# An encoder layer with cross-attention: the prologue's zeroing of k's stacks, split of Wk and first q stacks moved

## The chip, the cores and the metric

The kernel runs on one core of one Trainium2 chip. The metric is device time in microseconds (us); the kernel before takes 1766.06 us, the median of three runs (1765.77 to 1766.79). The engines are TensorE (PE; PEld is its weight load), VectorE (DVE), ScalarE (ACT), GpSimd (POOL) and SyncE (SP), which here only issues DMAs ("SPq" is its sequencer).

## The reference

One transformer layer on 128 sequences of 128 tokens with 256 features, in float32. Queries come from `x`, keys and values from `ctx_1024`; 16 heads of 16; the mask is strict, and the first query's attention is set to zero.

```python
q = (query @ Wq + bq).reshape(b, s, N_HEADS, D_K).transpose(0, 2, 1, 3)
k = (key @ Wk + bk)...; v = (values @ Wv + bv)...
scores = jnp.einsum('bhqd,bhkd->bhqk', q, k) / jnp.sqrt(jnp.float32(D_K))
scores = jnp.where(j < i + mask, scores, NEG_INF)
attn = jax.nn.softmax(scores, axis=-1)
attn = attn.at[:, :, 0, :].set(0.0)
attn_out = einsum('bhqk,bhkd->bhqd', attn, v)... @ Wo + bo
x = layer_norm(query + attn_out, ln1_g, ln1_b)
ffn = jax.nn.relu(x @ W1 + b1) @ W2 + b2
out = layer_norm(x + ffn, ln2_g, ln2_b)
```

## The kernel before

The 128 sequences go in 64 groups of two (256 tokens). Every product in float32 is made of three products of a "hi" and a "lo" part: ACT writes the hi part (a rounding copy out of PSUM), DVE writes the lo part (the rest). Weights are split in the same way by DVE, in `split_weight(i)`: for Wq (`i` = 0) a scaling of the raw weight in place (L637), then for each weight a rounding copy (L647, CAST) and a subtraction (L651).

Each engine runs its own list of instructions, written out by hand as `iteration(it)`; semaphores alone connect the engines, and within an engine nothing overtakes. One iteration works on several groups at different stages: the scores of group `it`, the projections of group `it+1`, the loads of group `it+2` or `it+3`, the feed-forward part of groups `it-2` and `it-3`. The first iterations are the prologue; what stands ahead of the loop (loads, weight splits, constants, zeroing) is done once.

For the scores of one group, q and k have to lie in "stacks" on 96 partitions, three parts (hi, hi, lo against hi, lo, hi) of 32 rows each:

- `q_stack` is filled by twelve DMAs from SBUF to SBUF, six for each half `i` of the heads (`stack_q`, L228 to L235). They wait for `taken["q"]`, that is for DVE's lo parts of q (`q_lo`).
- `k_stack` is filled by way of DRAM: `spill_k` (L237) stores the hi part of k (after ACT's `k_hi`), then the lo part (after DVE's `k_lo`), and `stack_k` (L246) loads four and two DMAs of 128 KB from there, each after its spill has landed.
- Half of `k_stack` must be zero. POOL zeroes both buffers of it once (L872, 96 x 4096 each), directly behind the mask, and then both `v_sb` (L874); `stack_k(0, ...)` waits for both (`s_kzero`).

SP issues all DMAs, in this order: Wq, x and ctx of group 0, Wk, five small columns, Wv, Wo, W1, nine broadcast rows; then `iteration`: in the iteration at -3 `stack_q(0, 0)` (six DMAs) and the first spill of k, in the iteration at -2 the loads of group 1's ctx and x, the second spill, the six loads into `k_stack`, W2 (four loads), `stack_q(0, 1)` (six DMAs), and `stack_q(1, 0)`.

DVE in the prologue: the split of Wq; the lo parts of group 0's ctx and x (`c_lo`, `x_lo`); behind `x_lo(0)` the scaling of q's bias by a quarter (`scale_bq`, L656, a 128 x 2 instruction) and the split of Wk; then `q_lo(0)`, `k_lo(0)`, and the splits of Wv, Wo and W1. ACT's `q_hi(0)` and `k_hi(0)` wait for that scaling (`s_wscaled`, 2). PE's q projection waits for the split of Wq and for `x_lo`, the k projection for the split of Wk and `c_lo`. Behind k's projection of group 0 PE folds an offset through W1 (L363).

The scores of a unit (`scores(g, m)`, L434) wait for `s_qstack[0]` and all of `k_stack` at m = 0, and for `s_qstack[1]` at m = 1. On PE, q's projection of the next group stands between the two. `q_hi(1)` may overwrite q only when all twelve DMAs of group 0 have landed.

Of the kernel before, what the change touches and what calls it, by code (L numbers as in the profile page):

```python
# [15 lines left out]
KC = D // P  # L16
# [10 lines left out]
QPART = (0, 0, 1)  # L27
# [14 lines left out]
def exists(g):  # L42

    return 0 <= g < NG
# [8 lines left out]
def encoder_layer(nc, x, ctx_in, Wq, bq, Wk, bk, Wv, bv, Wo, bo, ln1_g, ln1_b, W1, b1, W2, b2, ln2_g, ln2_b, out):  # L53
    ctx = ExitStack()
    with ctx:
# [46 lines left out]
        qT = sb("qT", [P, 2, KC, GT], F32R)  # L102
        kT = sb("kT", [P, 2, KC, GT], F32R)

        q_stack = [sb(f"q_stack{i}", [PARTS * 32, 4, KC, GT], F32R) for i in range(2)]
# [29 lines left out]
        taken = {n: sem(f"{n}_taken") for n in BANK}  # L135
# [51 lines left out]
        def f32(ap):  # L187

            return ap.bitcast(F32)
# [18 lines left out]
        @block.sync  # L208
        def _(sp):
            def load_x(g):  # L210
                if exists(g):
                    need(sp, full["xT"], g)
                    sp.dma_start(x_tok[:], x_v[g]).then_inc(s_x, 16)

            def load_c(g):
                if exists(g):
                    need(sp, full["cT"], g)
                    sp.dma_start(c_tok[:], c_v[g]).then_inc(s_c, 16)

            def next_x(g):  # L220
                if g > 0:
                    load_x(g)

            def next_c(g):
                if g > 0:
                    load_c(g)

            def stack_q(g, i):  # L228
                if exists(g):
                    sp.wait_ge(taken["q"], KC * (g + 1))  # L230
                    need(sp, s_scores, (g - 1) * UNITS)
                    for s, half in enumerate(QPART):
                        for j in (2 * i, 2 * i + 1):
                            sp.dma_start(f32(q_stack[g % 2][32 * s:32 * s + 32, j]),  # L234
                                         f32(qT[32 * j:32 * j + 32, half])).then_inc(s_qstack[i], 16)  # L235

            def spill_k(g, part):  # L237
                if exists(g):
                    if part == 0:
                        sp.wait_ge(s_hi["k"], KC * (g + 1))  # L240
                    else:
                        sp.wait_ge(taken["k"], KC * (g + 1))
                    need(sp, s_kstack, 16 * 2 * PARTS * (g - 1))
                    sp.dma_start(k_dram[g % 2, part].rearrange("c p t -> p c t"), f32(kT[:, part])).then_inc(s_kspill[part], 16)

            def stack_k(g, part):  # L246
                if exists(g):
                    sp.wait_ge(s_kspill[part], 16 * (g + 1))
                    need(sp, s_scores, (g - 1) * UNITS)
                    if g == 0:  # L250
                        sp.wait_ge(s_kzero, 2)
                    for s, half in enumerate(KPART):
                        if half == part:
                            for e in range(2):
                                sp.dma_start(f32(k_stack[g % 2][32 * s + DK * e:32 * s + DK * (e + 1), :, e, :]),
                                             k_rows[g % 2, part, e]).then_inc(s_kstack, 16)
                    if g == 0 and part == 1:
                        load_weight(5)

            def load_residual(g):  # L260
                if exists(g):
                    need(sp, taken["wo"], g)
                    sp.dma_start(x_res[:], x_v[g]).then_inc(s_xres, 16)

            def store(g):
                if exists(g):
                    sp.wait_ge(s_o, g + 1)
                    sp.dma_start(out_v[g], o_tok[:]).then_inc(s_out, 16)

            def load_weight(i):  # L270
                dram_v = WEIGHTS[i][0].rearrange("(c p) n -> p c n", p=P)
                for raw, c, n in RAW[i]:
                    sp.dma_start(raw, dram_v[:, c:c + n, :]).then_inc(s_w[i], 16)

            def iteration(it):
                next_c(it + 3)
                next_x(it + 3)
                spill_k(it + 2, 1)
                stack_k(it + 2, 0)
                stack_k(it + 2, 1)  # L280
                stack_q(it + 2, 1)
                load_residual(it + 1)
                store(it - 2)
                stack_q(it + 3, 0)
                spill_k(it + 3, 0)

            load_weight(0)
            load_x(0)
            load_c(0)
            load_weight(1)  # L290
            for dram, tile in COLS:
                sp.dma_start(tile[:], dram.rearrange("(c p) -> p c", p=P), allow_slow_non_contiguous=True).then_inc(s_wc, 16)
            for i in range(2, 5):
                load_weight(i)
            for dram, tile in ROWS:
                sp.dma_start(tile, dram.rearrange("(a n) -> a n", a=1).broadcast_to([P, D])).then_inc(s_wr, 16)
            for it in ITERATIONS:
                iteration(it)
            sp.wait_ge(s_out, 16 * NG)
# [215 lines left out]
        def _(act):  # L515
# [40 lines left out]
            def projection_hi(g, name, dst, bias):  # L556
                act.wait_ge(full[name], g + 1)
                if g == 0:
                    act.wait_ge(s_wc, 16 * len(COLS))
                    act.wait_ge(s_wscaled, 2)  # L560
                for c in range(KC):
                    nc.scalar.activation(dst[:, 0, c, :], ps_dense[BANK[name]][:, c * GT:(c + 1) * GT],  # L562
                                         ACT.Identity, bias=bias[:, c:c + 1]).then_inc(s_hi[name], 1)

            def q_hi(g):
                if exists(g):
                    for i in range(2):
                        need(act, s_qstack[i], 16 * 2 * PARTS * g)
                    projection_hi(g, "q", qT, bq_col)

            def k_hi(g):
                if exists(g):
                    for part in range(2):
                        need(act, s_kspill[part], 16 * g)
                    projection_hi(g, "k", kT, bk_col)

            def h_hi(g, n):
                if exists(g):
# [50 lines left out]
        def _(dve):  # L629
# [27 lines left out]
                dve.wait_ge(s_wscaled, 2)  # L657

            split_weight(0)

            def reciprocals(g, m):
                if exists(g):
# [19 lines left out]
            def x_lo(g):  # L682
                if exists(g):
                    take_lo("xT", xT, g)
                    if g == 0:
                        scale_bq()
                        split_weight(1)

            def c_lo(g):
                if exists(g):  # L690
# [170 lines left out]
        def _(pool):  # L861
# [6 lines left out]

            nc.gpsimd.affine_select(out=mask[:], in_=mask[:], compare_op=ALU.is_gt, fill=MASKED, base=0,
                                    pattern=[[-1, P]], channel_multiplier=1).then_inc(s_const, 1)  # L870
            for tile in k_stack:
                nc.gpsimd.memset(f32(tile[:]), 0.0).then_inc(s_kzero, 1)  # L872
            for tile in v_sb:
# [113 lines left out]
```

## Time and profile before

| | |
|---|---|
| median of three runs | 1766.06 us |
| profiled execution, its own time | 1769.79 us |
| its span | 1768.0 us |
| PE busy | 1690.4 us, 96% |
| DVE busy | 1529.6 us, 87% |
| ACT busy | 1418.4 us, 80% |
| POOL busy | 1362.2 us, 77% |
| mean granted clock of TensorE | 0.987 of full speed |

The span runs from the first to the last instruction of the program in the profile; the execution's own time is 1.8 us longer. Busy shares are means over the whole span: PE's share in forty slices is 4, 7 and then 9 tenths or more up to the last slice, so that the prologue, about the first 80 us, is where engines still wait for one another. Times in the rows are counted from the start of the span.

### The profile page before, as it was taken

The numbers are of one execution on the slowest core, as the hardware profiler recorded it, in microseconds if no ns is written. First come the engines' busy times: TensorE is split into PE (matmuls) and PEld (weight loads), VectorE is DVE, ScalarE is ACT, GpSimd is POOL, SyncE is SP. The second block draws the span as 40 slices with busy tenths as digits, with TensorE's granted clock in tenths as the row PEclk, the third lists the DMA queues.
The fourth block names the chain that finished last, engine by engine and source line by source line (L and its number), as shares of the span: only waits on it lengthen the run. The fifth ranks groups of instructions, "written<-read, shape, count | busy, mean of one in ns | idle before, by whom it ended". The sixth has DMA issues, their size and how long they took to land.

```text
span 1768.0 us, 54149 instructions
## 1 busy us (share of the span) xinstructions
PE 1690.4 (96%) x17184; PEld 1651.3 (93%) x17184; DVE 1529.6 (87%) x6744; ACT 1418.4 (80%) x5633; POOL 1362.2 (77%) x1230
## 2 busy tenths in 40 slices
PE   4799999999999999999999999999999999999997
PEld 4699999999999999999999999999999999999996
DVE  6688888888888888888888888888888888888885
ACT  2788888888888888888888888888888888888882
POOL 2477887887887887887887787787777777777886
PEclk8799999999999999999999999999999999999999
DMA  6664464564564564554554564564664663554530
GB/s 173 128 130 117 110 136 116 109 136 115 111 136 114 111 138 111 113 132 117 114 131 112 119 133 107 122 132 106 124 132 106 124 131 106 125 130 106 127 67 25
DMA packets 202619, 209.09 MB, mean 118 GB/s; under 512 B 26976, under 2 KB 177504, under 8 KB 202336
## 3 DMA queue, kind: packets, MB, share of 16 engines
q1 hardware_dynamic: 202336, 205.63, 51.5%
q8 instruction: 140, 2.29, 0.6%
q14 instruction: 143, 1.17, 0.3%
HBM read 104.87 MB, written 50.33 MB: 88 GB/s over the span
## 4 chain that ended last, share of the span: by engine, by line
PE 79%; DVE 15%; DMA 2%; POOL 2%; SPq 1%; issue 1%; POOLq 0%; ACT 0%; DVEq 0%; ACTq 0%
PE ps_dense L340 30%; PE ps_dense L350 20%; PE ps_probsT L455 11%; DVE u L770 8%; PE ps_att L469 6%; PE ps_scores L445 6%; PE ps_dense L323 5%; DVE ps_scores L670 3%; DVE cT L678 2%; DVE negmax L670 1%; SPq L234 1%; DMA k_stack<-k_spill 1%; POOL hT L890 1%; DMA k_spill<-kT 1%; DVE probs L637 0%
## 5 line engine op out<-in xcount | busy, mean ns | idle before, releaser
L524 ACT ACTIVATE probs<-ps_scores,negmax 128x128 f32<-128x128 f32 x2048 | 731.2, 391 | 13.0 <-DVE negmax L670 12.7
L882 POOL TENSOR_TENSOR probs<-probs,recip 128x512 f32<-128x512 f32 x512 | 537.3, 1050 | 251.0 <-DVE recip L664 251.0
L670 DVE CUSTOM_DVE_ANT_0 ps_scores<-ps_scores,mask 128x128 f32<-128x128 f32 x2048 | 531.1, 321 | 151.0 <-PE ps_scores L445 148.8
L524 ACT ACTIVATION_READ_ACCUMULATOR probs<-ps_scores,negmax 128x1 f32 x2048 | 475.4, 232 | 0.0
L890 POOL TENSOR_TENSOR hT<-h_f,hT 128x512 fp32r<-128x512 f32 x256 | 331.8, 1296 | 124.6 <-DVE h_f L740 124.6
L340 PE MATMUL ps_dense<-zT,w 128*128 128x256 f32 x3072 | 419.4, 286 | 2.1 <-DVE h_f L740 2.0
L350 PE MATMUL ps_dense<-w,hT 128*128 128x256 f32 x3072 | 417.2, 285 | 0.6 <-POOL hT L890 0.4
L340 PEld LDWEIGHTS ps_dense<-zT,w 128*128 128x128 f32 x3072 | 383.1, 189 | 14.9 <-issue 14.7
L350 PEld LDWEIGHTS ps_dense<-w,hT 128*128 128x128 f32 x3072 | 382.4, 189 | 0.9 <-issue 0.9
L536 ACT ACTIVATE probsT<-ps_probsT 128x508 f32<-128x508 f32 x512 | 318.1, 622 | 0.8 <-PE ps_probsT L455 0.8
L455 PE MATMUL ps_probsT<-ident,probs 128*128 128x128 f32 x2048 | 308.6, 274 | 0.1
L670 DVE DVE_READ_ACCUMULATOR2_ANT negmax<- 128x1 f32 x2048 | 287.3, 140 | 0.0
L584 ACT ACTIVATE hT<-ps_dense,b_col 128x256 fp32r<-128x256 f32 x512 | 215.4, 477 | 72.5 <-PE ps_dense L340 72.5
L740 DVE TENSOR_SCALAR h_f<-ps_dense,b_col 128x256 f32<-128x256 f32 x512 | 223.6, 478 | 38.3 <-ACT hT L584 35.9
L445 PE MATMUL ps_scores<-k_stack,q_stack 96*128 96x256 f32 x1024 | 235.4, 312 | 15.7 <-DMA k_stack<-k_spill 11.7
L770 DVE TENSOR_SCALAR u<-u,mv,rstd 128x256 f32<-128x256 f32 x256 | 242.9, 989 | 2.1 <-POOL rstd L924 1.3
L455 PEld LDWEIGHTS ps_probsT<-ident,probs 128*128 128x128 f32 x2048 | 237.6, 140 | 0.7 <-issue 0.7
L445 PEld LDWEIGHTS ps_scores<-k_stack,q_stack 96*128 96x128 f32 x1024 | 157.2, 192 | 17.9 <-issue 12.6
L469 PE MATMUL ps_att<-probsT,v_sb 128*32 128x128 f32 x4096 | 125.1, 274 | 0.0
L469 PEld LDWEIGHTS ps_att<-probsT,v_sb 128*32 128x32 f32 x4096 | 107.9, 110 | 8.7
L340 PE MATMUL ps_dense<-xT,wq 128*128 128x256 f32 x768 | 109.6, 295 | 4.9 <-DVE xT L678 4.9
L562 ACT ACTIVATE kT<-ps_dense,bk_col 128x256 fp32r<-128x256 f32 x128 | 53.7, 470 | 65.1 <-PE ps_dense L340 65.1
(74 smaller groups left out, 2301.5 us busy)
## 6 DMA issues: line engine op xcount, KB each, us to landing
q_stack<-qT SPq DMA_DIRECT2D x768, 64.0 KB, 2.4
k_stack<-k_spill SPq DMA_DIRECT2D x384, 128.0 KB, 4.6
k_spill<-kT SPq DMA_DIRECT2D x128, 256.0 KB, 3.4
x_tok<-in_x_dram SPq DMA_DIRECT2D x64, 256.0 KB, 3.2
c_tok<-in_ctx_dram SPq DMA_DIRECT2D x64, 256.0 KB, 3.0
x_res<-in_x_dram SPq DMA_DIRECT2D x64, 256.0 KB, 3.2
out_dram<-o_tok SPq DMA_DIRECT2D x64, 256.0 KB, 2.1
probsT<-in_L_xattn_W_dram SPq DMA_DIRECT2D x1, 1024.0 KB, 7.9
```

The source lines that it names most:

```text
L340: last = nc.tensor.matmul(ps_dense[BANK[name]][:, i * GT:(i + 1) * GT], w[:, a, kc, ch * P:(ch + 1) * P], acts[:, c, kc, :], start=(n == 0 ...
L350: last = nc.tensor.matmul(ps_dense[BANK[name]][:, b * D:(b + 1) * D], acts[:, a, kc, b * S:(b + 1) * S], w[:, c, kc, :], start=(starts and ...
L445: last = nc.tensor.matmul(bank[:, 2 * i:2 * i + 2, :], q_stack[g % 2][:, j, c, b * S:(b + 1) * S], k_stack[g % 2][:, 4 * c + j, :, b * S:( ...
L455: last = nc.tensor.transpose(ps_probsT[m % 2][:, i, :], probs[:, m % 4, i, :], ident[:])
L469: last = nc.tensor.matmul(ps_att[32 * j:32 * j + 32, (c * GB + b) * S:(c * GB + b + 1) * S], v_sb[g % 2][:, b, 4 * c + j, e:e + 2, :], pro ...
L524: last = nc.scalar.activation(probs[:, m % 4, i, :], ps_scores[m % 2][:, i, :], ACT.Exp, bias=negmax[:, m % 4, i:i + 1], scale=-1.0, accum ...
L536: nc.scalar.activation(probsT[:, (g * UNITS + m) % NPT, :, 1:S], ps_probsT[m % 2][:, :, 1:S], ACT.Copy).then_inc(s_pTsb, 1)
L670: last = nc.vector.tensor_tensor_reduce(ps_scores[m % 2][:, i, :], ps_scores[m % 2][:, i, :], mask[:], -1.0, -MASKED, ALU.add, ALU.min, ac ...
L740: last = nc.vector.tensor_scalar(h_f32[:, n % 2, i, :], ps_dense[BANK[f"f1_{n}"]][:, i * GT:(i + 1) * GT], b1_col[:, 2 * n + i:2 * n + i + ...
L770: nc.vector.tensor_scalar(u[:, b, :], u[:, b, :], mv[:, n, b, 0:1], rstd[:, n, b:b + 1], ALU.subtract, ALU.mult).then_inc(s_z, 1)
L882: nc.gpsimd.tensor_tensor(probs[:, m % 4], probs[:, m % 4], recip[:, m % 4, :].unsqueeze(2).broadcast_to([P, 4, S]), ALU.mult)\
L890: nc.gpsimd.tensor_tensor(hT[:, 1, 2 * n:2 * n + 2, :], h_f32[:, n % 2], f32(hT[:, 0, 2 * n:2 * n + 2, :]), ALU.subtract).then_inc(s_hlo[n ...
```

## The change

Four edits. (1) POOL waits for `s_wlo` = 2, the splits of Wq and Wk, before it zeroes `k_stack` and then `v_sb`. (2) DVE splits Wk directly behind Wq, no longer behind `scale_bq`. (3) The twelve DMAs of `q_stack` of group 0 are issued by ACT, directly behind `k_hi(0)` and after a wait for `taken["q"]`; SP leaves out `stack_q(0, 0)` and `stack_q(0, 1)`. (4) `stack_k` of group 0 waits for the first `k_stack` alone, that of group 1 for the second.

```diff
@@ stack_q (SP)
-                if exists(g):
+                if exists(g) and g > 0:
                     sp.wait_ge(taken["q"], KC * (g + 1))
@@ stack_k (SP)
-                    if g == 0:
-                        sp.wait_ge(s_kzero, 2)
+                    if g < 2:
+                        sp.wait_ge(s_kzero, g + 1)
@@ ACT
+            def stack_q0():
+                act.wait_ge(taken["q"], KC)
+                for i in range(2):
+                    for s, half in enumerate(QPART):
+                        for j in (2 * i, 2 * i + 1):
+                            act.dma_start(f32(q_stack[0][32 * s:32 * s + 32, j]),
+                                          f32(qT[32 * j:32 * j + 32, half])).then_inc(s_qstack[i], 16)
+
...
                     projection_hi(g, "k", kT, bk_col)
+                    if g == 0:
+                        stack_q0()
@@ DVE
             split_weight(0)
+            split_weight(1)
...
                     take_lo("xT", xT, g)
                     if g == 0:
                         scale_bq()
-                        split_weight(1)
@@ POOL
+            pool.wait_ge(s_wlo, 2)
             for tile in k_stack:
                 nc.gpsimd.memset(f32(tile[:]), 0.0).then_inc(s_kzero, 1)
```

On DVE, at the start of the program, before the change (`probs` holds the raw weights here; rows give the line, the operation, what is written and read, and its shape):

```order
L637 TENSOR_SCALAR probs<-probs 128x512
L647 CAST wq<-probs 128x512
L651 TENSOR_TENSOR wq<-probs,wq 128x512
L678 TENSOR_TENSOR cT<-ps_dense,cT 128x512
L678 TENSOR_TENSOR xT<-ps_dense,xT 128x512
L656 TENSOR_SCALAR bq_col<-bq_col 128x2
L647 CAST wk<-probs 128x512
L651 TENSOR_TENSOR wk<-probs,wk 128x512
L700 SCALAR_TENSOR_TENSOR qT<-ps_dense,bq_col,qT 128x256 x2
```

The same place on DVE with the change (its line numbers are ten or eleven higher):

```order
L647 TENSOR_SCALAR probs<-probs 128x512
L657 CAST wq<-probs 128x512
L661 TENSOR_TENSOR wq<-probs,wq 128x512
L657 CAST wk<-probs 128x512
L661 TENSOR_TENSOR wk<-probs,wk 128x512
L689 TENSOR_TENSOR cT<-ps_dense,cT 128x512
L689 TENSOR_TENSOR xT<-ps_dense,xT 128x512
L666 TENSOR_SCALAR bq_col<-bq_col 128x2
L710 SCALAR_TENSOR_TENSOR qT<-ps_dense,bq_col,qT 128x256 x2
```

The two instructions that split Wk moved ahead of the lo parts of ctx and x; the scaling of the bias now comes last of these, behind the point at which POOL is let go.

On SP, behind the last broadcast row, before the change:

```order
L296 DMA be_row<-in_L_xattn_ln_b_dram 128x256
L234 DMA q_stack<-qT 32x512 x6
L244 DMA k_spill<-kT 128x2x256
L218 DMA c_tok<-in_ctx_dram 128x2x256
L213 DMA x_tok<-in_x_dram 128x2x256
L244 DMA k_spill<-kT 128x2x256
L255 DMA k_stack<-k_spill 16x8x256 x6
L273 DMA u<-in_L_xattn_W_dram 128x2x256 x2
L273 DMA y_b<-in_L_xattn_W_dram 128x2x256
L273 DMA o_tok<-in_L_xattn_W_dram 128x2x256
L234 DMA q_stack<-qT 32x512 x12
```

The same place on SP with the change (`u`, `y_b` and `o_tok` receive W2):

```order
L296 DMA be_row<-in_L_xattn_ln_b_dram 128x256
L244 DMA k_spill<-kT 128x2x256
L218 DMA c_tok<-in_ctx_dram 128x2x256
L213 DMA x_tok<-in_x_dram 128x2x256
L244 DMA k_spill<-kT 128x2x256
L255 DMA k_stack<-k_spill 16x8x256 x6
L273 DMA u<-in_L_xattn_W_dram 128x2x256 x2
L273 DMA y_b<-in_L_xattn_W_dram 128x2x256
L273 DMA o_tok<-in_L_xattn_W_dram 128x2x256
L234 DMA q_stack<-qT 32x512 x6
```

Six DMAs are gone from ahead of the first spill of k, and of the twelve behind W2 only group 1's six are left; the twelve of group 0 stand on ACT, between `k_hi(0)` and `c_hi(1)`.

## Rows read from the trace of the kernel before

**Rows 1.** Chain that ended last, prologue: start us, us, what.

```profile
12.97 2.91 PE ps_dense L340 x12
...
21.48 0.58 SPq L244
...
23.18 3.69 DMA k_spill<-kT
...
32.82 3.95 DMA q_stack<-qT
36.82 0.52 PE ps_scores L445 x2
```

**Rows 2.** Waits of PE, whole span: us in total, times, longest.

```profile
PE ps_scores L445 <- DMA k_stack<-k_spill: 11.7, 3, 5.5
...
PE ps_scores L445 <- DMA q_stack<-qT: 0.8, 1, 0.8
```

**Rows 3.** Timeline, first 15 us: start us, us, what [idle before <-releaser].

```profile
1.84 6.96 POOL L872 MEMSET k_stack<- 96x4096 f32 x2
2.24 0.47 SPq L273 DMA_DIRECT2D probs<-in_L_xattn_Wk_dram  x1
...
3.72 6.71 DVE L637 TENSOR_SCALAR probs<-probs 128x512 f32<-128x512 f32 x1 [3.72 <-DMA probs<-in_L_xattn_Wq_dram]
...
4.28 1.22 SPq L292 DMA_DIRECT2D g_col<-in_L_xattn_ln_g_dram  x1
...
8.74 1.41 POOL L874 MEMSET v_sb<- 128x768 f32 x2
...
12.93 0.43 DVE L647 CAST wk<-probs 128x512 fp32r<-128x512 f32 x1
```

**Rows 4.** Line L764, whole span: duration ns min/median/max, first and last start.

```profile
L764 DVE TENSOR_SCALAR var_eps<-mv x128: 168/173/1189, 76.7 to 1761.1; 128x2 f32<-128x2 f32 x128
```

**Rows 5.** Timeline near 1736 us, where the longest of these stands.

```profile
1736.49 1.27 POOL L890 TENSOR_TENSOR hT<-h_f,hT 128x512 fp32r<-128x512 f32 x1 [1.50 <-DVE h_f L740]
1736.60 1.19 DVE L764 TENSOR_SCALAR var_eps<-mv 128x2 f32<-128x2 f32 x1
```

**Rows 6.** DMA issues: KB each, median us from issue to landing (Wk).

```profile
probs<-in_L_xattn_Wk_dram SPq DMA_DIRECT2D x1, 256.0 KB, 4.6
```

**Rows 7.** Timeline, 17 to 34 us.

```profile
17.46 0.84 ACT L562 ACTIVATE kT<-ps_dense,bk_col 128x256 fp32r<-128x256 f32 x2 [0.72 <-PE ps_dense L340]
17.68 3.76 SPq L234 DMA_DIRECT2D q_stack<-qT  x6
18.33 0.88 DVE L700 SCALAR_TENSOR_TENSOR kT<-ps_dense,bk_col,kT 128x256 fp32r<-128x256 f32 x2 [0.68 <-ACT kT L562]
...
26.41 0.60 ACT L541 ACTIVATE cT<-ps_dense 128x512 fp32r<-128x512 f32 x1 [8.11 <-PE ps_dense L323]
...
27.90 0.69 DVE L678 TENSOR_TENSOR xT<-ps_dense,xT 128x512 fp32r<-128x512 f32 x1
...
32.71 0.76 PE L445 MATMUL ps_scores<-k_stack,q_stack 96*128 96x256 f32 x2 [5.48 <-DMA k_stack<-k_spill]
...
33.27 2.76 PE L340 MATMUL ps_dense<-xT,wq 128*128 128x256 f32 x12
```

**Rows 8.** Windows: stretch, us, busy of PE, PEld, DVE, ACT, POOL, PEclk, DMA share, GB/s.

```profile
18.00:20.00 2.00, 2.00 (x18) 2.00 (x18) 1.63 (x4) 0.30 (x1) 0.00 (x0) 0.87 0.59 183
20.00:22.00 2.00, 2.00 (x10) 1.97 (x10) 1.30 (x3) 0.00 (x0) 0.00 (x0) 0.50 0.40 98
22.00:24.00 2.00, 0.06 (x1) 0.00 (x0) 1.80 (x4) 0.00 (x0) 0.00 (x0) 0.50 0.66 200
24.00:26.00 2.00, 0.74 (x4) 0.74 (x5) 1.97 (x2) 0.00 (x0) 0.00 (x0) 0.50 1.07 352
26.00:32.00 6.00, 1.23 (x6) 0.83 (x4) 2.50 (x4) 1.19 (x2) 0.00 (x0) 0.50 1.14 158
...
36.00:40.00 4.00, 2.19 (x17) 1.95 (x16) 2.65 (x18) 2.50 (x12) 0.64 (x1) 0.93 0.00 0
```

## The prediction

> **What bounds the kernel now.** I read the page first, then the chain of waits, then the waits of PE, then the timeline and the DMA windows of the prologue. PE is busy for 96% of the span, so nothing that this change touches can shorten the steady part; what it can do is let the steady part begin earlier. The change is confined to the first 40 us, and the question is how much earlier group 0's scores run, and whether that shift reaches the end.
>
> The chain of the prologue [rows 1] runs through q's projection of group 0 (12.97 to 15.88), then through SP's issues: the first spill of k at 21.48, the second spill, 23.18 to its landing at 26.87, further issues, and the last `q_stack` transfer, issued at 32.82 and landed at 36.77, on which unit 1's scores start at 36.82. PE's waits [rows 2] say the same: 11.7 us in three waits for `k_stack`, and 0.8 us in one for `q_stack`. The first of the three ends at 32.71 [rows 7], where group 0's scores begin. So two waits end last: k's way through DRAM for unit 0, q's DMAs behind it on SP for unit 1. Behind unit 1 stand q's lo part, SP's issues for group 1 and the next wait for `k_stack`; all of it hangs on this chain, and the DMA engines are empty between 36 and 40 us [rows 8], so no transfer is left over that could hold the following group at a fixed time. A shift of unit 1's scores is therefore carried on, one for one.
>
> **The change, part by part.**
>
> *The split of Wq.* The scaling of Wq starts at 3.72, as its DMA lands, and takes 6.71 us; the same engine rounds as many elements in 0.43 us [rows 3]. Beside it stand POOL's four memsets, 1.84 to 10.15 in one piece, and it ends 0.28 us behind the last. DVE was held off until POOL was through all four, not only through the one that was running at 3.72. With POOL waiting, I take 0.45 us: 4.2. Rounding (0.43) and subtraction (0.69, the same size as in [rows 7]) end at 5.4.
>
> *The split of Wk behind it.* Wk is issued at 2.24 [rows 3] and lands 4.6 us later [rows 6], at 6.8. Rounding and subtraction: 8.1. The lo parts of ctx and x, 0.69 us each, now end at about 9.5 in place of 12.8, so q's projection runs from 9.6 to 12.5 (2.91 [rows 1]) and k's, taken as no longer, ends by 15.4.
>
> *The zeroing.* POOL starts at 8.1 and needs what it needed before, 10.15 − 1.84 = 8.3 us: until 16.4. `k_stack` is ready long before the first load into it, so the wait itself costs nothing, and POOL has nothing else to do before the first scores. But behind the waiting zeroing comes the scaling of q's bias, which DVE reaches at about 9.5. Is so small an instruction (128 x 2) held as Wq's scaling was? Line L764 has the same form: 173 ns as a median, 1189 at most [rows 4], and that longest one starts while POOL works and ends 30 ns behind it [rows 5]. So I expect it to be held to the end of the four memsets, 16.4, with only 0.2 us of its own. Everything that waits for it (ACT's hi parts of q and k, and DVE's lo parts behind it on its queue) starts there: q's hi part 16.5 to 17.3, k's 17.3 to 18.2 (0.84 each), q's lo part to 18.2, k's to 19.1 (0.88). Before, k's hi part ended at 18.30 and its lo part at 19.21 [rows 7]. The 3.3 us that PE gains on the projections are lost again here: these edits alone are worth about 0.1 us.
>
> *The SP queue.* This is where the gain is. Before, the first spill could be issued only behind six q transfers (17.68 to 21.44 [rows 7]), at 21.48. Now it goes at 18.2: 3.2 us earlier, and with it the loads of group 1, the second spill (k's lo part at 19.1 is in time) and `k_stack`'s six loads. Were nothing else in the way, `k_stack` would land, and group 0's scores start, 3.2 us earlier.
>
> *The transfers themselves.* The twelve q transfers now run on ACT's queue from 18.2 on, one per 0.63 us if ACT issues as SP does (3.76 / 6 [rows 7]), up to 25.8, beside the spills and the loads that `k_stack` waits for. Alone, they took a share of 0.40 between 20 and 22 us [rows 8], so 0.25 us of all engines each, 3.0 us for twelve. Between 22 and 24 us, with the spill and the load of ctx alone, the share is 0.66, so there is room; from 24 us on it is above 1, so there is none. Shifted by 3.2 us, the full stretch begins at 20.8. Bounds: none of the twelve delays the spills and `k_stack` (0), or all do (3.0). The first four run in the room; of the next four, beside the end of the loads at 352 GB/s, I count all (1.0); of the last four, beside `k_stack`'s own loads, half (0.5), since the engines move only 158 GB/s there [rows 8] at a share above 1 and so wait for something that is not their own rate. Taken: 1.5 us. Group 0's scores start 3.2 − 1.5 = 1.7 us earlier, at 31.0.
>
> The Trainium skill states, in "DMA: Bandwidth & Descriptors", section "Issuing engines are not separate DMA queues", that transfers from any issuing engine run on the same 16 DMA engines and that a second issuer only saves issue time; taken at its word for the whole stretch, that is the bound of 3.0, and the sum would be 1.0 us in place of 2.5. No run here shows yet two issuers at once.
>
> *Unit 1's wait.* q's projection for group 1 ends at 36.03 [rows 7], unit 1's scores wait until 36.82. With all twelve q transfers landed by about 28.5, this 0.8 us goes. What is late next there is q's projection itself, and it waits for nothing new: x's lo part of group 1 ended at 28.59 before [rows 7] and hangs on ACT, which is free for it at 25.8, against 26.41 before. ACT's 7.6 us of issues lie in the 8.11 us in which it was idle [rows 7]; that cover has 0.6 us left.
>
> Sum: 1.7 + 0.8 = 2.5 us. Against the profiled execution, 1769.8 becomes 1767.3; its own time is 3.7 us above the median of the runs, and its span 1.9; against the median, 1766.06 − 2.5 = **1763.6 us**.
>
> **Rivals.**
>
> *1. The bias is not held so long.* If DVE gets its turn at the end of the memset that is running (8.1 + 3.5 = 11.6), or so small an instruction is not held, q's hi part starts at 12.5 with the projection, and k's spill is issued up to 3 us earlier still. The gain of that is between 0 and 3, since the DMA engines are then at a share of 0.59 with the broadcast rows [rows 8]; I take 1.4, which gives 1762.2. For it: most of L764 takes 173 ns. Against it: [rows 4, 5], and Wq's scaling, which passed the ends of three memsets without getting its turn [rows 3]. In the Trainium skill, "SBUF — State Buffer", section "Who interferes with whom", the pair of ports that both engines share is held by one instruction for its length and the other blocks until that one finishes; the trace agrees that it blocks, not that one instruction's length is the end of it.
>
> *2. ACT issues more slowly than SP: slower.* ACT's hi part of ctx for group 1 stands behind the twelve issues, and q's projection comes 2.2 us behind that one's start (26.41 to 28.59). For unit 1's scores to come no later than 36.82, ACT must be through by 36.82 − 2.76 − 2.2 = 31.9, so at 1.1 us per issue the gain is gone, and each 0.1 us more costs 1.2 us. SP's slow issues took 1.22 us [rows 3]; at that price, with 0.04 between them, ACT ends at 33.3 and the kernel is 1.4 us slower, 1767.5; at 1.45 it is past 1769.6. Against it: SP's issues of this very shape take 0.63.
>
> *3. The gain is swallowed.* Group 0's scores come earlier, but a later wait, of group 1's `k_stack` above all, ends where it ended: 1766. Against it stand the empty DMA engines at 36 to 40 us; for it, that 11.7 us of waits for `k_stack` shows how much else hangs on SP.
>
> **How the numbers follow.** Forecast, with its own bounds of 1.0 to 4.0 us (all or none of the q transfers in the way, 1765.1 to 1762.1): 0.66. Rival 1: 0.19. Rival 2: 0.06. Rival 3: 0.09. The likeliest is the forecast, 1763.6. The range takes its bounds, the better half of rival 1 at the low end and rival 3 at the high end: 1761.7 to 1766.0. What can be told from no change is 0.2%, 3.5 us: below 1762.5 is faster, above 1769.6 slower. Faster: two thirds of rival 1 (0.12) and the end of the forecast with under 0.5 us of delay (0.10), 0.22. Slower: the dear end of rival 2 and what I have not seen, 0.05. Same: 0.73.
>
> **What would show it.** In the changed kernel's profile: Wq's scaling at about 0.45 us; POOL's zeroing from 8.1 to 16.4; the bias's scaling from 9.5 to 16.4, with q's hi part behind it; the first spill at 18.2 in place of 21.48; twelve issues on ACT at 0.63 us, the last before 26; group 0's scores between 29.5 and 32.5; no wait for `q_stack` between units 0 and 1. The prediction is wrong if the bias's scaling is short, if ACT's issues are past 1 us, or if the 2.5 us at unit 1 are not found at the end.

## The result, and the profile after

The changed kernel takes 1763.75 us (median of 22 runs, 1762.15 to 1767.34); the kernel before, run beside it, takes 1766.94 us (22 runs, 1764.46 to 1770.44). The ratio is 0.9983, with a 95% interval of 0.9977 to 0.9990: 3.0 us less, between 1.8 and 4.1. The prediction gave 1763.6 us and a gain of 2.5 us. The time came out as forecast, but two of the steps behind it did not: they were wrong in opposite directions and nearly cancelled, so that the agreement is in part luck.

The page of the changed kernel, span and busy times:

```profile
span 1761.7 us, 54151 instructions
...
PE 1688.8 (96%) x17184; PEld 1649.7 (94%) x17184; DVE 1525.3 (87%) x6744; ACT 1418.2 (81%) x5633; POOL 1362.3 (77%) x1230
```

This span is 6.3 us shorter than the profiled one of before, twice what the medians say. The profiled execution of before was 2.9 us above the median of the 22 runs beside the changed kernel, and this one 0.3 below its own; what of the difference between two profiles belongs to the change has to be read in the prologue, unit by unit. The timeline of the changed kernel there (start us, us, engine, line, what, count [idle before <-releaser]):

```profile
3.80 0.43 DVE L647 TENSOR_SCALAR probs<-probs 128x512 f32<-128x512 f32 x1 [3.80 <-DMA probs<-in_L_xattn_Wq_dram]
...
8.07 6.98 POOL L883 MEMSET k_stack<- 96x4096 f32 x2 [6.17 <-DVE wk L661]
...
9.45 2.15 DVE L666 TENSOR_SCALAR bq_col<-bq_col 128x2 f32<-128x2 f32 x1
9.68 2.90 PE L340 MATMUL ps_dense<-xT,wq 128*128 128x256 f32 x12 [1.50 <-DVE xT L689]
...
12.61 0.84 ACT L562 ACTIVATE qT<-ps_dense,bq_col 128x256 fp32r<-128x256 f32 x2 [3.80 <-PE ps_dense L340]
...
14.66 0.60 ACTq L570 DMA_DIRECT2D q_stack<-qT  x1
15.30 7.54 ACTq L570 DMA_DIRECT2D q_stack<-qT  x11
15.52 0.38 SPq L244 DMA_DIRECT2D k_spill<-kT  x1
...
17.45 1.16 SPq L244 DMA_DIRECT2D k_spill<-kT  x1
...
31.27 0.76 PE L445 MATMUL ps_scores<-k_stack,q_stack 96*128 96x256 f32 x2 [4.82 <-DMA k_stack<-k_spill]
...
34.37 0.90 PE L445 MATMUL ps_scores<-k_stack,q_stack 96*128 96x256 f32 x4
```

Wq's scaling takes 0.43 us, not 6.71 [rows 3]; the bias's scaling takes 2.15 us, and ends at 11.60, half-way through the two zeroings of `k_stack` that run from 8.07 to 15.05; q's hi part then waits for its projection and for nothing else. The first spill is issued at 15.52 (21.48 before [rows 1]), 6 us earlier, but group 0's scores begin at 31.27 (32.71 [rows 7]), only 1.4 us earlier. Unit 1's begin at 34.37 in place of 36.82 [rows 1], with no wait for `q_stack` ahead of them: 2.45 us.

Where the other 4.5 us of unit 0 went is in the DMA view (what, issuer, count, KB each, us from issue to landing), in narrow windows on the last broadcast row (issued at 12.82) and on the first spill (15.52):

```profile
be_row<-in_L_xattn_ln_b_dram SPq DMA_DIRECT2D x1, 128.0 KB, 8.3
...
k_spill<-kT SPq DMA_DIRECT2D x1, 256.0 KB, 6.6
```

The last row lands at 12.82 + 8.3 = 21.1, and the spill, which is queued behind it, at 15.52 + 6.6 = 22.1. In the kernel before the last row, issued at 12.53, had landed at 20.1 when the spill was issued at 21.48, and the spill took 2.4 us:

```profile
be_row<-in_L_xattn_ln_b_dram SPq DMA_DIRECT2D x1, 128.0 KB, 7.6
...
k_spill<-kT SPq DMA_DIRECT2D x1, 256.0 KB, 2.4
```

So the issue moved by 6.0 us and the landing by 1.7 (23.9 to 22.1). The windows of the changed kernel show that the engines are occupied at that time (stretch, us, busy of PE, PEld, DVE, ACT, POOL, PEclk, DMA share, GB/s):

```profile
18.00:20.00 2.00, 2.00 (x11) 2.00 (x11) 0.53 (x1) 0.00 (x0) 0.00 (x0) 0.50 0.72 255
20.00:22.00 2.00, 1.40 (x7) 1.32 (x7) 0.49 (x2) 0.00 (x0) 0.00 (x0) 0.50 1.10 343
22.00:24.00 2.00, 0.21 (x1) 0.21 (x2) 1.97 (x3) 0.00 (x0) 0.00 (x0) 0.50 1.09 331
24.00:26.00 2.00, 1.57 (x7) 1.18 (x7) 1.97 (x2) 0.60 (x1) 0.00 (x0) 0.50 1.12 226
26.00:31.00 5.00, 0.45 (x3) 0.04 (x1) 1.82 (x4) 0.60 (x1) 0.00 (x0) 0.50 1.04 219
```

The stretch with a share above 1 begins at 20 us and lasts to the end of `k_stack`'s loads; in [rows 8] it began at 24. The chain that ended last (start us, us, what) is the same chain, with the second spill in it more than twice as long (3.69 before [rows 1]):

```profile
17.45 8.99 DMA k_spill<-kT
26.46 0.30 SPq L255
26.80 4.33 DMA k_stack<-k_spill
31.27 0.76 PE ps_scores L445 x2
32.03 2.50 PE ps_dense L340 x12
34.53 0.25 PE ps_scores L445 x2
```

It lands at 26.46, where it landed at 26.87 before [rows 1]. PE's waits (us in total, times, longest) fall from 11.7 to 10.3 us for `k_stack`, and the row for `q_stack` [rows 2] is gone:

```profile
PE ps_scores L445 <- DMA k_stack<-k_spill: 10.3, 3, 4.8
```

### The profile page after: what moved, and what is told of

The parts are those of the page before. It is cut to its first block, busy times and chain, and to the rows that moved or that the text cites. A ratio compares the mean times of both kernels' runs of the same rounds, so it can differ in the third digit from the quotient of the medians.

```text
span 1761.7 us, 54151 instructions
## 1 busy us (share of the span) xinstructions
PE 1688.8 (96%) x17184; PEld 1649.7 (94%) x17184; DVE 1525.3 (87%) x6744; ACT 1418.2 (81%) x5633; POOL 1362.3 (77%) x1230
## 4 chain that ended last, share of the span: by engine, by line
PE 80%; DVE 15%; POOL 2%; DMA 2%; issue 1%; SPq 0%; ACT 0%; POOLq 0%; DVEq 0%; ACTq 0%
PE ps_dense L340 31%; PE ps_dense L350 20%; PE ps_probsT L455 11%; DVE u L780 8%; PE ps_att L469 7%; PE ps_scores L445 6%; PE ps_dense L323 5%; DVE ps_scores L681 3%; DVE cT L689 2%; DVE negmax L681 1%; DMA k_spill<-kT 1%; POOL hT L901 1%; DMA k_stack<-k_spill 1%; DMA c_tok<-in_ctx_dram 0%; POOL probs L893 0%
## 5 line engine op out<-in xcount | busy, mean ns | idle before, releaser
L445 PE MATMUL ps_scores<-k_stack,q_stack 96*128 96x256 f32 x1024 | 234.6, 311 | 13.4 <-DMA k_stack<-k_spill 10.3
```

What stands on the lines that cost most here:

```text
L445: last = nc.tensor.matmul(bank[:, 2 * i:2 * i + 2, :], q_stack[g % 2][:, j, c, b * S:(b + 1) * S], k_stack[g % 2][:, 4 * c + j, :, b * S:( ...
```

## The experiments

The quoted texts name the theories by letters, which are those of the moment when each was written. The questions were three: what holds DVE's instruction beside POOL, what the spill of k waits for, and whether a shift of the prologue reaches the end. Each median stands beside that of the kernel before from the same set of runs. Where the text says "one execution", there is one profile and its time, too little for a ratio; every start that is read from a timeline is of one execution too.

**Edit 3 undone** (q's transfers back on SP, the other edits kept):

```diff
-                if exists(g) and g > 0:
+                if exists(g):
                     sp.wait_ge(taken["q"], KC * (g + 1))
...
-                    if g == 0:
-                        stack_q0()
```

> Edit 3 undone (SP issues the twelve q transfers as before), edits 1, 2 and 4 kept. Theory A: the gain comes from the earlier projections (q's hi part at 12.6 us, since the bias's scaling is held only to the end of the running memset), and transfers on ACT's queue delay k's way about as much as SP's issues did. Then the first spill goes at about 18.2 us, k_stack lands at about 30, unit 1's scores start at about 34.4 as in the changed kernel, and the time is within 0.7 us of it (1763 to 1764.5). Theory B: taking the six issues off SP is the gain; then unit 1 starts after 36 us and the time is about that of the kernel before (1766 to 1767).

Measured: 1764.19 us beside 1767.05, ratio 0.9989 (0.9980 to 0.9997). Its timeline:

```profile
9.13 2.23 DVE L656 TENSOR_SCALAR bq_col<-bq_col 128x2 f32<-128x2 f32 x1
...
17.98 0.58 SPq L244 DMA_DIRECT2D k_spill<-kT  x1
...
29.52 0.76 PE L445 MATMUL ps_scores<-k_stack,q_stack 96*128 96x256 f32 x2 [5.12 <-DMA k_stack<-k_spill]
...
33.41 0.79 PE L445 MATMUL ps_scores<-k_stack,q_stack 96*128 96x256 f32 x4 [0.56 <-DMA q_stack<-qT]
```

The spill is issued 2.5 us later than in the changed kernel, yet group 0's scores begin 1.75 us earlier: SP issues no transfer of q here between the first spill and the last load of `k_stack`. Unit 1 has 0.56 us of its wait for `q_stack` back and still begins 1.0 us earlier. In the prologue of this profile edits 1, 2 and 4 carry all of the gain, and edit 3 costs. The two times, 1764.19 and 1763.75, can't be told apart.

**Edit 3 alone**, on the kernel before:

```diff
-                if exists(g):
+                if exists(g) and g > 0:
...
+                    if g == 0:
+                        stack_q0()
```

> Edit 3 alone on the kernel before (ACT issues the twelve q transfers; zeroing and Wk's split where they were). Theory A: the first spill goes at 18.3 us in place of 21.48, but twelve transfers run beside it and delay k_stack by up to 3 us: unit 0's scores at 31.5 to 32.5, unit 1's at about 35, time 1.5 us below the kernel before. Theory B: nearly all of the gain is here: unit 0's scores at 30 to 31, unit 1's at 33 to 34, time 2.5 to 3.5 us below the kernel before.

Measured: 1764.96 us beside 1767.05, ratio 0.9991 (0.9981 to 1.0000), an interval that reaches no change. The profile has the first spill at 19.21, group 0's scores at 33.97 and unit 1's at 37.09, later than before's 32.71 and 36.82. None of the expected starts came: with twelve issues of q on ACT beside it, k's way was longer by more than the earlier issue brought. What it is worth at the end stays open within 0 to 3.4 us; that it brings nothing at unit 1 is seen in one execution.

**What holds the bias's scaling, its size or its place?** A product over 128 x 512 (Wv's raw weight times 1.0) put ahead of it, on the changed kernel:

```diff
                     take_lo("xT", xT, g)
                     if g == 0:
+                        dve.wait_ge(s_w[2], 16)
+                        raw = RAW[2][0][0]
+                        nc.vector.tensor_scalar(raw, raw, 1.0, None, ALU.mult).then_inc(s_probe, 1)
+                        dve.wait_ge(s_probe, 1)
                         scale_bq()
```

> The changed kernel with one more DVE instruction ahead of the bias's scaling: Wv's raw values times 1.0, 128 x 512, the form of Wq's scaling; it starts at about 9.5 us, while the first of POOL's four memsets runs (8.07 to 11.57). Theory P (a held instruction goes on at the end of the memset that runs): it ends at about 11.9, and the bias's scaling, now held by the second memset, at about 15.1. Theory S (a wide instruction is held to the end of all four memsets, a 128 x 2 one is not): it ends at 16.7 and the bias's scaling 0.2 us behind it.

Measured in one execution, 1766.25 us; the timeline:

```profile
8.30 7.24 POOL L888 MEMSET k_stack<- 96x4096 f32 x2 [6.40 <-DVE wk L662]
...
9.68 2.41 DVE L700 TENSOR_SCALAR probs<-probs 128x512 f32<-128x512 f32 x1
12.12 3.44 DVE L667 TENSOR_SCALAR bq_col<-bq_col 128x2 f32<-128x2 f32 x1
```

The large instruction ends at 12.09, at the end of the first zeroing; the small one behind it is held from 12.12 to 15.56, to the end of the second. Size is not it: each is held to the end of the memset that was running (theory P).

**Why then was Wq's scaling held through all four before?** On the kernel before, POOL waits for its own constants ahead of the zeroing, which are done within 0.1 us of that point:

```diff
+            pool.wait_ge(s_const, 2)
             for tile in k_stack:
```

> The kernel before, with one wait on POOL ahead of the four memsets, for its own two masks (already there at 1.9 us), so that the memsets follow a wait as in the changed kernel but start at the same time as before. Open is why Wq's scaling (6.71 us) was held through all four memsets while the bias's scaling and a wide instruction in the changed kernel were held only to the end of the running one. Theory W (the wait ahead of the memsets makes the difference): Wq's scaling ends at 5.6 to 5.7, 0.3 us behind the first memset. Theory F (something of the first DVE instruction or of this time in the program makes it): it still ends at about 10.4.

And, on the kernel before, a product on memory of its own (`scratch`, 128 x 512, declared ahead with a semaphore) ahead of Wq's scaling, so that DVE's first such instruction doesn't wait for a DMA:

```diff
+            nc.vector.memset(scratch[:], 1.0).then_inc(s_probe, 1)
+            dve.wait_ge(s_probe, 1)
+            nc.vector.tensor_scalar(scratch[:], scratch[:], 2.0, None, ALU.mult).then_inc(s_probe, 1)
             split_weight(0)
```

> The kernel before, with two more DVE instructions ahead of Wq's scaling, on a buffer of their own: a fill and a product, each 128 x 512, from about 1.95 us on, while the first memset runs. Theory F1 (only the first DVE instruction of this kind in a program is held through the chain): the product is held to about 10.4 and Wq's scaling follows in 0.43 us. Theory P (held to the end of the running memset): the product ends at 5.6, Wq's scaling is held by the second memset and ends at about 9.4. Theory W of the run beside it (no wait ahead of the memsets): both end behind the fourth memset, at 10.4 and 10.9.

One execution of each, 1763.78 and 1765.85 us. The timeline with POOL's wait:

```profile
1.96 7.23 POOL L873 MEMSET k_stack<- 96x4096 f32 x2
...
3.85 1.89 DVE L637 TENSOR_SCALAR probs<-probs 128x512 f32<-128x512 f32 x1 [3.85 <-DMA probs<-in_L_xattn_Wq_dram]
5.78 3.69 DVE L647 CAST wq<-probs 128x512 fp32r<-128x512 f32 x1
...
9.14 1.68 POOL L875 MEMSET v_sb<- 128x768 f32 x2
```

and with the extra product and no wait on POOL:

```profile
1.84 6.96 POOL L878 MEMSET k_stack<- 96x4096 f32 x2
...
2.58 7.85 DVE L663 TENSOR_SCALAR scratch<-scratch 128x512 f32<-128x512 f32 x1
...
8.74 1.41 POOL L880 MEMSET v_sb<- 128x768 f32 x2
10.35 0.41 DVE L639 TENSOR_SCALAR probs<-probs 128x512 f32<-128x512 f32 x1
```

With a wait on POOL ahead of the same memsets Wq's scaling ends at 5.74, at the end of the first; without it the product is held through all four, to 10.43. So theory P alone is not enough. That a wait ahead of the memsets lets DVE in at the first end (theory W) fits these two, and the next runs show its exception. That only the first such instruction of a program is held through all four (theory F1) fits the second profile as well, but not the first.

**POOL's one wait alone, and the changed kernel once more.** The first is the edit with `s_const` again; the second has no edit.

> The kernel before with the one wait of POOL for its own masks ahead of the four memsets, and nothing else changed. In its one profile DVE's Wq scaling ended at 5.74 us in place of 10.43, but the two instructions behind it were held in turn, and unit 1's exponentials began at 37.74 in place of 38.50. Theory A (what counts is when unit 1 of group 0 starts, shifted one for one to the end): 0.5 to 1 us below the kernel before, 2 us above the changed kernel run beside it. Theory V (the executions differ by 2 us and more in what comes later, and the gain at the end doesn't follow unit 1): the two differ by less than 1 us or in the other direction.

> The changed kernel again, beside the kernel with POOL's wait alone, on one chip. Theory A: 2.5 to 3.5 us below the kernel before, as in the first comparison; its profile shows unit 1's exponentials within 0.7 us of 35.95. Theory V: the profile's group 3 starts more than 1 us away from 101.95 although the prologue's first 36 us agree.

Measured: the wait alone 1763.67 us beside 1765.62, ratio 0.9990 (0.9981 to 0.9999), 1.8 us faster (0.2 to 3.4); the changed kernel 1761.99 us, ratio 0.9981 (0.9972 to 0.9990). One line on POOL thus brings a part of the gain, about half by these medians. With it group 0's scores begin at 30.91, 0.4 us before those of the changed kernel, but unit 1 still waits for `q_stack`, 1.31 us, and begins at 35.55. The two times, 1.8 us below the kernel before and 1.7 above the changed kernel, are nearer to theory A than to V, within intervals of some 3 us. The timeline of the changed kernel's second profile:

```profile
7.80 6.96 POOL L883 MEMSET k_stack<- 96x4096 f32 x2 [5.90 <-DVE wk L661]
9.10 5.68 DVE L666 TENSOR_SCALAR bq_col<-bq_col 128x2 f32<-128x2 f32 x1
...
16.50 0.38 SPq L244 DMA_DIRECT2D k_spill<-kT  x1
...
31.20 0.77 PE L445 MATMUL ps_scores<-k_stack,q_stack 96*128 96x256 f32 x2 [6.46 <-DMA k_stack<-k_spill]
...
36.85 4.63 SPq L234 DMA_DIRECT2D q_stack<-qT  x6
```

This profile shows two things. The same kernel has its bias held for 5.68 us here, to the end of the second zeroing, and the spill issued 1 us later; and group 0's scores begin at 31.20, against 31.27. So these 3.2 us of the bias do not reach PE: the spill lands when the rows ahead of it are through. And two executions of one kernel, equal to 0.2 us at unit 1, stand 1 us apart when ACT starts on group 1's probabilities (54.69 and 53.71) and 2 us at group 3's (103.93 and 101.95); where they part, SP's six issues for group 1 take 4.63 us here and 3.76 in the first. A shift of under 2 us behind group 0 can't be read from one profile each.

**The rows out of the way.** On the changed kernel, the nine broadcast rows are issued behind `k_stack`'s six loads:

```diff
@@ stack_k, group 0, behind its last load
+                        for dram, tile in ROWS:
+                            sp.dma_start(tile, dram.rearrange("(a n) -> a n", a=1).broadcast_to([P, D])).then_inc(s_wr, 16)
@@ ahead of the loop
-            for dram, tile in ROWS:
-                sp.dma_start(tile, dram.rearrange("(a n) -> a n", a=1).broadcast_to([P, D])).then_inc(s_wr, 16)
```

> The changed kernel with the nine broadcast rows' loads moved from behind W1 to behind k_stack's loads, ahead of W2. Theory A (the DMA engines are the bound of k's way now: the spills queue behind 1.1 MB of broadcast rows): the first spill lands at about 18 in place of 22.16, k_stack at about 27 in place of 31.13, and the lo part of group 1's x (27.9) is next; unit 1's scores at 31 to 32 in place of 34.4, time 2.5 to 3.5 us below the changed kernel (about 1760.7). Theory C (k's way is bound by its own chain of two spills and six narrow loads, whatever runs beside): k_stack lands at 30 or later, less than 1 us gained.

Measured: 1763.02 us beside 1767.05, ratio 0.9978 (0.9970 to 0.9987). Its timeline:

```profile
15.02 0.37 SPq L244 DMA_DIRECT2D k_spill<-kT  x1
...
28.36 0.77 PE L445 MATMUL ps_scores<-k_stack,q_stack 96*128 96x256 f32 x2 [5.38 <-DMA k_stack<-k_spill]
...
31.49 1.17 PE L445 MATMUL ps_scores<-k_stack,q_stack 96*128 96x256 f32 x4
```

The spill, issued 0.5 us earlier than in the changed kernel, lands at 18.2 and not at 22.1, and unit 0 and unit 1 begin 2.9 us earlier: the rows were what it stood behind. Whether that reaches the end is not settled. The time that was expected, some 1760.7 us, was not reached, and the ratio overlaps with that of the changed kernel. Against the changed kernel's first profile, 2.65 us at ACT's start on unit 1 are 1.9 at group 1, 0.4 at group 2 and 0.1 at group 3; against its second profile, 2.8 us at unit 1 are 2.9, 2.1 and 2.1. So the profiles do not show that what is won ahead of group 0 is lost behind it.

**q's transfers held back until both spills have landed**, on the changed kernel:

```diff
             def stack_q0():
                 act.wait_ge(taken["q"], KC)
+                act.wait_ge(s_kspill[1], 16)
```

> The changed kernel with ACT's twelve q transfers issued only when the second spill of k has landed. Theory Z (q's transfers delay the broadcast rows, the spills and the loads of ctx and x, but cost nothing beside k_stack's own loads): the second spill lands at 23 to 24 us in place of 26.44, k_stack at 28.5 to 29.5 in place of 31.13, with the q transfers still running. Theory Y (each of them costs its 0.25 us wherever it runs): k_stack lands at 30.5 to 32. In both, group 0's scores come later than in the changed kernel, because ACT's copies for group 1 stand behind the issues.

Measured in one execution, 1764.66 us; the timeline:

```profile
14.79 0.38 SPq L244 DMA_DIRECT2D k_spill<-kT  x1
...
16.31 0.55 SPq L244 DMA_DIRECT2D k_spill<-kT  x1
...
24.17 7.68 ACTq L571 DMA_DIRECT2D q_stack<-qT  x12
...
34.40 0.80 PE L445 MATMUL ps_scores<-k_stack,q_stack 96*128 96x256 f32 x2 [9.93 <-DMA q_stack<-qT]
```

The second spill lands at 24.09. With q's transfers beside it, it lands at 26.46 in the first profile of the changed kernel and at 24.68 in the second, whose chain has

```profile
18.26 6.42 DMA k_spill<-kT
```

so that they cost it 2.4 us once and 0.6 us the other time. `k_stack`'s last load lands at 30.8, though, and not at 28.5 to 29.5: moved beside those loads, the twelve cost something there too (theory Y against Z). An estimate of the landing without any of them is 24.09 plus the 5.7 us from that landing to the last load's in the kernel before (26.87 to 32.57), 29.8. By it the twelve delay `k_stack` by 1.0 us here and by 1.3 in the changed kernel (31.13; 31.06 in its second profile); with q on SP it lands at 29.4, 1.7 us before the changed kernel. Group 0's scores wait here for `q_stack` itself, not for ACT's copies, as was expected. The last broadcast row lands at 21.1 here as well, without any transfer of q beside it.

**Two tries to keep the rows' gain**, both on the kernel with the rows late. First, W2's split of DVE in a gap of group 1:

```diff
-                        split_weight(5)
...
+                if it == 1:
+                    split_hi(5)
...
+                if it == 1:
+                    split_lo(5)
```

> The kernel with the broadcast rows behind k_stack's loads, and W2's split (4.0 us of DVE) moved from ahead of group 0's first normalisation to the two stretches in which DVE waits for group 1's first scores. Theory D (the 2.65 us gained at unit 1 there were lost because DVE's split of W2 and the normalisation behind it ended last at group 2): the shift at group 2's first exponentials grows from 5.8 to 7 us or more against the profiled kernel before, time 1 to 2 us below that kernel (1761 to 1762). Theory K (the third wait for k_stack ended last and hides it): group 2 starts where it did, time unchanged (1763).

Then, on top of it, the second spill of k ahead of the loads of ctx and x in the iterations up to 0:

```diff
+                if it <= 0:
+                    spill_k(it + 2, 1)
                 next_c, next_x
...
-                spill_k(it + 2, 1)
+                if it > 0:
+                    spill_k(it + 2, 1)
```

> The same, and for groups 0 to 2 the second spill of k is issued ahead of the loads of the next group's ctx and x (0.5 MB). Theory K: k's way is the bound of groups 1 and 2, each k_stack lands 1.0 to 1.4 us earlier after its first spill, group 2 starts 2 us or more earlier than in the run beside it, time about 1760. Theory D: only W2's split mattered, and this changes less than 0.5 us.

Measured: 1763.62 and 1766.26 us beside 1765.34, ratios 0.9990 (0.9981 to 0.9999) and 1.0004 (0.9995 to 1.0013). The first shows why in its timeline:

```profile
52.67 2.10 DVE L652 TENSOR_TENSOR w<-u,w 128x512 fp32r<-128x512 f32 x2
...
54.70 1.22 DVE L652 TENSOR_TENSOR w<-y_b,w 128x512 fp32r<-128x512 f32 x1
...
55.84 1.76 DVE L652 TENSOR_TENSOR w<-o_tok,w 128x512 fp32r<-128x512 f32 x1
```

Four subtractions span 4.9 us there, beside POOL's work, where four at the price of [rows 7] (0.69) take 2.8; they stand ahead of group 1's second unit, whose probabilities start 3.1 us later than with the rows late alone (58.65 against 55.57); 0.9 us of that is there at group 1's first unit already (52.76 against 51.82), ahead of these subtractions. So the theory that W2's split is what swallows the gain (D) was not tested fairly: the new place lies on the chain itself. In the second, one profile has group 0 1.6 us and group 1 1.4 us earlier than in the first, but its runs are not faster: their median is 2.6 us above the first one's. Neither of the times expected of it came, and this is not settled.

## Why the prediction was right, and where it was not

*What bounds the kernel.* Confirmed: PE's share stays at 96%, and both waits named (k's way through DRAM for unit 0, `q_stack` for unit 1) behaved as such. The second is gone.

*The splits of Wq and Wk.* Right. 0.43 us for 0.45; POOL is let go at 8.07 for 8.1; q's projection starts at 9.68 for 9.6.

*The zeroing, and the bias's scaling behind it.* This step failed. It was to be held to 16.4, through all four memsets, and was held to 11.60 in one execution and to 14.78 in another of the same kernel. The rows behind it [rows 3 to 5] were read rightly in that a small instruction is held as a large one; what did not follow from them is that it passes the ends of memsets. Where POOL issued the memsets without a wait ahead, DVE's instruction was held through all four in each of three kernels profiled (6.71, 6.86 and 7.85 us). With a wait ahead it got its turn at the end of the running memset in nine profiles out of ten, and in the tenth at the next end. Both were on the same four memsets, so what decides is not their length. On the kernel before, the wait alone made the difference in two profiles of two; how it does so, and why it did not once in the changed kernel, stays open. The Trainium skill, "SBUF — State Buffer", section "Who interferes with whom", has the ports held for one instruction; by that rule the bias ends at 11.6, as in the first profile, and Wq's scaling ends in the kernel before at the first memset's end, which its 6.71 us contradict, as the 5.68 us of the second profile do for the bias.

*The SP queue.* This step failed the other way. The spill was forecast at 18.2 and came at 15.52, 2.7 us earlier; but it was taken to land as fast as before (2.4 us), and it took 6.6, behind broadcast rows that land until 21.1. The prediction had read the share of 0.59 between 18 and 20 us as the broadcast rows [rows 8] and used it only to price the first rival; it did not ask when the last of them lands (20.1 us in the kernel before). The landing, issued plus latency, shows what binds:

| kernel | last row ahead lands | first spill issued | lands |
|---|---|---|---|
| q held back | 21.1 | 14.79 | 21.8 |
| changed kernel | 21.1 | 15.52 | 22.1 |
| changed kernel, second profile | 20.4 | 16.50 | 21.1 |
| wide product | 19.9 | 17.28 | 20.6 |
| edit 3 undone | 20.3 | 17.98 | 21.7 |
| edit 3 alone | 19.7 | 19.21 | 22.4 |
| POOL's wait alone | 19.9 | 20.07 | 22.5 |
| kernel before | 20.1 | 21.48 | 23.9 |
| rows late | none ahead | 15.02 | 18.2 |

Over the first 3.2 us of issue times the landing moves by 1.5 us, and not in their order: it comes 0.7 to 1.4 us behind the last row. Issued later, the spill lands 2.4 to 3.2 us behind its own issue. The rows' move takes 4 us off the landing. So the bias held to 11.60 or to 14.78 made no difference to group 0's scores; held to 15.56, behind the wide product, they begin at 31.84, 0.6 us later. At the second spill, on which the last two loads of `k_stack` wait, the two errors come to 0.4 us: with q held back it lands at 24.09, 2.8 us earlier than before, where 3.2 was forecast.

*Where the gain comes from.* This failed with the two steps above. The prediction put the gain on the SP queue, with edit 3, and held the other edits to be worth about 0.1 us, since the bias would take back what the projections gain. With edit 3 undone the kernel is, by its ratio, still 1.9 us faster than before (0.5 to 3.5), and its unit 1 begins 3.4 us earlier; with edit 3 alone unit 1 begins 0.3 us later than before. By these starts the other edits bring the gain at unit 1; the times of the two kernels, 1764.19 and 1764.96 us, are too near each other to tell their shares at the end.

*The transfers themselves.* The size held, 1.5 us taken and 1.0 to 1.7 by the two experiments on edit 3, the smaller values by an estimate; the way it was split did not. The first four were to run free in a stretch with room; there was none, since the rows had shifted the spill into the full stretch from 20 us on, and the second spill alone lost 2.4 us in one profile and 0.6 in the other. In the Trainium skill, "DMA: Bandwidth & Descriptors", section "Issuing engines are not separate DMA queues", a second issuer gives no second set of DMA engines; the delay of SP's spill by ACT's transfers agrees.

*Unit 0 and unit 1.* Group 0's scores were forecast at 31.0 and begin at 31.27; unit 1's gain was 2.5 and is 2.45. By the chain it is 2.3: q's projection for group 1 ends at 34.53, 1.5 us before the 36.03 that the prediction read from [rows 7], and the 0.8 us of wait are gone; nothing new waits there, as forecast.

*ACT's issues.* Right in what it needed: twelve in 8.2 us, 0.68 each for 0.63, the last at 22.8, ahead of the 25.8 allowed. The second rival (1.1 us each) didn't come. Two issuers seem to slow each other a little: SP's second spill took 1.16 us to issue, 0.64 in the second profile of the same kernel, and 0.53 with edit 3 undone.

*Carried one for one.* The measured 3.0 us (1.8 to 4.1) agrees with 2.5, and doesn't prove it. The late rows brought unit 1 another 2.65 us and the ratio only from 0.9983 to 0.9978; carried one for one, it would be about 0.9968, just outside that kernel's interval (0.9970 to 0.9987). With the interval of the changed kernel beside it, this leaves open whether the rule held there. The empty DMA engines at 36 to 40 us, the ground for it, say nothing of the chain through SP's issues, DVE and k's spills of groups 1 to 3.

*The rivals.* The first had its premise happen, the bias not held so long, and its price (1.4 us) not: the rows' queue took it. The third did not happen to this change, whose gain is at least 1.8 us; whether it happened to the late rows is open.

No version here is shown to beat the changed kernel: the one with the late rows has the lowest ratio, 0.9978, inside the interval of the changed kernel's 0.9983.

## What to carry to other kernels

Before you move a transfer's issue forward, ask when what is queued ahead of it on the same issuer lands; its latency from the old place, where the rows ahead had landed, does not go with it. An early transfer is worth the move of its landing, not of its issue, and the test is to take away what stands ahead. When a time agrees, check the steps one by one: here an issue 2.7 us earlier and a latency 4.2 us longer than forecast lay on top of each other in one term. And take a second profile of the same kernel before you read a shift behind the prologue: here two of them, equal to 0.2 us at unit 1, stood 2 us apart at group 3.

## What the runs showed of the hardware

- A 128 x 2 product on DVE is held beside POOL's memsets to the end of one, as a 128 x 512 product is: 2.15 and 5.68 us in two profiles of one kernel, against 0.16 us in the kernel before, where no memset ran beside it.
- How long is not fixed by the program. With the same instructions, DVE was let in at the first end of a memset once and at the second another time; without a wait ahead of the memsets not before the fourth, three times in three.
- A wait on POOL ahead of its memsets, which delayed them by 0.1 us, made the kernel 1.8 us faster (0.2 to 3.4).
- Issuing a DMA may take longer while ACT and SP both issue: k's second spill took SP 0.55 to 1.16 us in six profiles with q's transfers on ACT beside it, and 0.47 to 0.55 in six without.
- A 256 KB store took 2.4 us from issue to landing where the broadcast rows issued ahead of it had landed, and 6.6 and 7.0 us where they had not.
